# Linear attention: attention products and MLP products in runs of their own, ScalarE's moves first

**Trace summary.** One profiled execution on the slowest core, in us unless ns is written; L12 is line 12 of the kernel. 1 busy time (PEld: TensorE's weight loads), 2 busy tenths in 40 slices (PEclk: granted clock), 3 DMA queues, 4 the chain that ended last, 5 costly groups with the idle time before them and its releaser, 6 DMA issues. The chain is left out here.

```text
span 2789.5 us, 42839 instructions
## 1 busy us (share of the span) xinstructions
PE 2246.0 (81%) x15196; PEld 1529.7 (55%) x15196; DVE 1768.2 (63%) x4423; ACT 1388.1 (50%) x3630; POOL 718.1 (26%) x472
## 2 busy tenths in 40 slices
PE   5888887987988797897555888777776988689977
PEld 4666664663654464564335776243423766466647
DVE  5555555875964794794655664338355999447863
ACT  3444444763864584683621224554554765316750
POOL 0000001641640461461022431000010878041000
PEclk8999999989999998999767989798987999778986
DMA  1000002000100210110102320000001221100010
GB/s 54 13 13 13 13 1 73 21 20 19 24 17 5 81 25 12 24 28 4 47 9 54 74 53 18 11 11 3 6 11 33 87 72 53 64 10 1 2 64 16
DMA packets 79044, 80.94 MB, mean 29 GB/s; under 512 B 28624, under 2 KB 63952, under 8 KB 77808
## 3 DMA queue, kind: packets, MB, share of 16 engines
q1 hardware_dynamic: 78832, 78.19, 9.8%
HBM read 53.94 MB, written 8.52 MB: 22 GB/s over the span
## 5 line engine op out<-in xcount | busy, mean ns | idle before, releaser
L1016 ACT ACTIVATE window_s<-window_s,window_soft 128x128 f32<-128x128 f32 x512 | 197.8, 394 | 5.0 <-DVE window_soft L1179 5.0
L1094 POOL TENSOR_TENSOR window_pa<-window_pa,window_pb 128x1024 f32<-128x1024 f32 x64 | 151.5, 2366 | 152.3 <-DVE window_pb L1161 152.3
L1086 POOL TENSOR_TENSOR window_s<-window_s,window_soft 128x512 f32<-128x512 f32 x128 | 133.0, 1040 | 218.6 <-DVE window_soft L1116 218.4
L1179 DVE CUSTOM_DVE_ANT_0 window_s<-ps,window_mask,window_nrn 128x128 f32<-128x128 f32 x512 | 148.7, 347 | 46.7 <-PE ps L861 29.9
L3129 DVE TENSOR_TENSOR_SCAN mamba_bx<-ps,mamba_ab 128x256 f32<-128x256 f32 x256 | 154.6, 670 | 18.9 <-PE ps L2915 18.9
L824 PE MATMUL ps<-window_wa,window_sh 128*128 128x512 f32 x256 | 132.4, 643 | 41.6 <-DVE window_pb L1161 28.9
L417 PE MATMUL ps<-linattn_h,linattn_wb 128*128 128x512 f32 x192 | 107.5, 647 | 55.2 <-ACT linattn_h L494 55.2
L3299 ACT ACTIVATE rope_p<-ps,rope_mx 128x128 f32<-128x128 f32 (+1 forms) x256 | 104.3, 419 | 53.1 <-DVE rope_mx L3353 53.1
L2912 PE MATMUL ps<-mamba_m,mamba_xt 128*128 128x129 f32 x512 | 102.8, 283 | 29.6 <-ACT mamba_m L2987 20.6
L582 POOL TENSOR_TENSOR linattn_y<-linattn_y,linattn_wa 128x512 f32<-128x512 f32 x24 | 28.3, 1179 | 374.6 <-DVE linattn_xn L621 374.6
L83 PE MATMUL ps<-x,consts 128*128 128x512 f32 x120 | 78.4, 814 | 46.1 <-PEq L53 40.5
(11 more groups left out here) (607 smaller groups left out, 6243.3 us busy)
## 6 DMA issues: line engine op xcount, KB each, us to landing
mamba_cbr<-mamba_c SPq DMA_DIRECT2D x32, 512.0 KB, 3.6
window_vs<-window_vt SPq DMA_DIRECT2D x64, 128.0 KB, 2.3
delta_xi<-delta_x SPq DMA_DIRECT2D x16, 512.0 KB, 5.1
switch_w<-in_switch_w SPq DMA_DIRECT2D x4, 2048.0 KB, 10.0
window_wa<-in_window_wa SPq DMA_DIRECT2D x4, 1152.0 KB, 6.8
linattn_wb<-in_linattn_wb SPq DMA_DIRECT2D x6, 513.0 KB, 3.6
window_wb<-in_window_wb SPq DMA_DIRECT2D x4, 537.5 KB, 7.7
window_sh<-y SPq DMA_DIRECT2D x16, 128.0 KB, 2.2
```

The source lines that it names most:

```text
L1016: a = nc.scalar.activation(s[:, k % 2, e, c, :], s[:, k % 2, e, c, :], ACT.Exp, scale=-1.0, bias=soft[:, k % 2, e, 1, c:c + 1], accum_out= ...
L1086: nc.gpsimd.tensor_tensor(s[:, k % 2, e], s[:, k % 2, e], soft[:, k % 2, e, 3, :].unsqueeze(2).to_broadcast([P, QC, P]), ALU.mult)\
L1094: nc.gpsimd.tensor_tensor(own, own, pb[:, :, :, :].rearrange("p a h d -> p (a h d)"), ALU.add)\
L1179: v = nc.vector.tensor_tensor_reduce(s[:, k % 2, e, c, :], K.ps[:, B_S + e, toks(c, P)], mask[:, k % 2, :], nrn[:, k % 4, h:h + 1], 3e38, ...
```

**Old kernel.**

- median of 3 runs: 2787.95 us (2787.81 to 2790.35)
- the profiled execution: 2791.28 us
- its span: 2789.5 us
- TensorE busy: 2246.0 us (81%)
- VectorE busy: 1768.2 us (63%)
- ScalarE busy: 1388.1 us (50%)
- GpSimd busy: 718.1 us (26%)
- mean granted TensorE clock: 0.890

**Reference program.**

```python
# x: (b, t, 128), 8 heads of 16 features
h = layernorm(y, ln1_w, ln1_b)
q, k, v = h @ wq, h @ wk, h @ wv
q = softmax(q, axis=-1)                      # over the 16 features of a head
k = softmax(k, axis=-2)                      # over the tokens of a sequence
context = einsum('bhnd,bhne->bhde', k, v)
y = y + einsum('bhnd,bhde->bhne', q, context) @ wo + bo
h = layernorm(y, ln2_w, ln2_b)
y = y + leaky_relu(h @ w1, 0.01) @ w2        # 128 -> 512 -> 128
```

**Patch.** The order of three engines' instructions within a step is written anew. TensorE does its attention products one after the other, `contexts` ahead of `queries`, and the four hidden products behind them. ScalarE does the moves of keys, queries and the second norm before the `rstd` of the next unit, the weights' scaling before the exponentials, and the four `leaky` last. VectorE masks the context before the queries' maxima. Every instruction and every wait stays what it was.

```diff
@@ TensorE @@
                 if m:
                     turn(1, s - 2)
-                    hidden(s - 2, 0)
-                if a:
-                    queries(s)
-                if m:
-                    hidden(s - 2, 1)
                 if b:
                     contexts(s - 1)
                 if a:
+                    queries(s)
                     keys(s)
-                if m:
-                    hidden(s - 2, 2)
                 if b:
                     weigh(s - 1)
                 if a:
                     project_values(s)
-                if m:
-                    hidden(s - 2, 3)
                 if b:
                     project(s - 1)
+                if m:
+                    for c in range(CH):
+                        hidden(s - 2, c)
@@ ScalarE @@
                 if a:
                     move_h(0, s)
+                if b:
+                    move_keys(s - 1)
+                    move_queries(s - 1)
+                if m:
+                    move_h(1, s - 2)
                 if s + 1 < NJ:
                     first_rstd(s + 1)
                 if s + 1 < N:
                     rstd(0, s + 1)
                 if b:
-                    move_keys(s - 1)
-                    move_queries(s - 1)
-                if m:
-                    move_h(1, s - 2)
-                    leaky(s - 2, 0)
+                    scale_weights(s - 1)
                 if a:
                     query_exps(s)
-                if m:
-                    leaky(s - 2, 1)
-                if a:
                     key_exps(s)
-                if m:
-                    leaky(s - 2, 2)
-                if b:
-                    scale_weights(s - 1)
-                if a:
                     move_values(s)
                 if m:
-                    leaky(s - 2, 3)
+                    for c in range(CH):
+                        leaky(s - 2, c)
                 if b:
                     rstd(1, s - 1)
@@ VectorE @@
                 if s + 1 < N:
                     stats(0, s + 1)
+                if b:
+                    mask_context(s - 1)
                 if a:
                     query_shift(s)
                 if s + 1 < N:
                     normalise(0, s + 1)
-                if b:
-                    mask_context(s - 1)
                 if a:
                     key_max(s)
                     query_softmax(s)
```

**Forecast.** TensorE was taken to bound the stage. Steps 20 x 1.22 = 24.4, clock 8.8, start 5, end -0.2 - 1.3 + 0.3, given as 36.8 us, off the median 2787.95: 2751 us, range 2743 to 2761.

**After the run.** The kernel now needs 1.4% less time.

The changed kernel takes 2748.99 us (median of 4 runs, 2746.09 to 2750.52) against 2789.04 us (4 runs, 2787.81 to 2790.35). The ratio is 0.9855, with a 95% interval of 0.9838 to 0.9872: 40 us less, where 2751 and 37 us less were forecast. The span of the profiled execution went from 2789.5 to 2748.7 us.

The account below looks back on a forecast made before the run.

Parts of the forecast that it names:

- What bounds the kernel: TensorE bounds the stage with 20 equal steps (342.16 us), idling 2.33 us before `hidden(0)` for ScalarE's second layer-norm move.
- ScalarE's moves: ScalarE's moves ahead of the next unit's `rstd`: second norm 1.4 us earlier, worth about 1.4 us a step.
- Attention in one run: TensorE's attention products grouped: `project_values` idles 0.31 us for the queries' subtraction; the mask is done in time.
- The hidden run: Four grouped hidden products on two PSUM banks: 4.49 us until the output products, losing 0.9 us a step, without slack.
- The step: Each of the 20 equal steps goes from 16.67 to 15.45 us, 1.22 less; bounds 15.24 and 16.1.
- The clock: TensorE's clock no longer falls in six of the 20 steps: 8.8 us gained, bounds 0 and 8.8.
- The start: Steps 1 and 2, where the keys' copy waited for `first_rstd` and `rstd`: 5 us gained, bounds 1 and 8.
- The end: Last three steps of the stage: 0.2 and 1.3 us longer, then 0.3 us earlier.
- the clock didn't fall: Rival on TensorE's clock: falls in six steps as before, 2760 us, chance 0.10; in every step, about 2780, chance 0.03.
- `key_exps` moved forward by 2.8 us in the step: Answers the rival that ScalarE's key exponentials stay late, delaying `leaky` and output products: 2813 us, chance 0.05.
- the idle didn't merely move: Answers the rival that 2.5 us idle return before `project_values` and among hidden products: 2780 to 2788 us, chance 0.04.
- two banks don't suffice: Answers the rival that two PSUM banks hide the evacuation, hidden products taking 3.6 us: 2733 us, chance 0.05.

Follow-up runs that it names:

- experiment 1: Kernel before, with only ScalarE's `first_rstd` and `rstd` of the next unit put behind `move_h(1)`: 2747.58 us, ratio 0.985.
- Experiment 2: Changed kernel, but `first_rstd` and `rstd` of the next unit back ahead of ScalarE's moves: 2786.1 us, ratio 0.9992.
- experiment 4: Changed kernel, but `mask_context` back behind `query_shift` and `normalise` on VectorE: 2801.43 us, ratio 1.0042.
- experiment 6: Changed kernel, but `project` put behind the four hidden products on TensorE: 2748.6 us, ratio 0.9851.
- experiment 5: Changed kernel, but hidden products rotate through three PSUM banks in place of two: 2748.73 us, ratio 0.9849.
- Experiment 7: Kernel before, with eight products of constants added on TensorE in the idle ahead of `hidden(0)`: 2781.9 us, ratio 0.9963.
- experiment 3: Changed kernel, but hidden products spread among the attention products again, with ScalarE's order adapted and its moves still first: 2717.45 us, ratio 0.9744.

**Why the prediction was right.**

It named 36.8 us (its terms add up to 37.0); the spans differ by 40.8, of which 443.64 - 406.43 = 37.2 lie in this stage and 3.6 in later stages, inside the spread just shown. The mechanism was right. That the stage's sum is met within 0.4 us is in part luck, since the step's term was 1.4 us too large and the start's 1.65 too small. By its own steps:

- *What bounds the kernel.* Right, with one slip of reading: the "nine groups of 8 passes" are four such groups and five products to 512 columns of 2 long passes each. All take about 0.9 us, so the starts worked out from them stand.
- *ScalarE's moves.* Right in mechanism and size. Forecast M+5.65 for `contexts`, measured M+5.66; experiment 1 made of this part alone 15.30 us a step, for which the prediction had taken step 23 (15.24) as the model. Experiment 2 shows the converse: without it hardly anything is gained (1.6 us in this stage, and no difference clear of noise in the medians).
- *Attention in one run.* The wait for the queries' subtraction is there: `project_values` at M+9.20 for M+9.11, with 0.20 us of idle for 0.31. The mask was in time, and experiment 4 shows that it had to be.
- *The hidden run.* 4.44 us for 4.49, with `key_exps` at M+10.81 for 10.69 and `leaky(0)` at M+12.20 for 12.08. That there is no slack was forecast and experiment 6 shows it. On what the 0.9 us consist of the prediction said little: experiment 5 gives 0.15 to the two banks and 0.69 to the wait for the last `leaky`. The rule that it weighed, from the Trainium skill, Perfetto Trace Analysis, section Matmuls, is that independent groups should rotate through different PSUM banks. The traces agree with it inside the run, where a third bank gives the 0.15 us; it gives no more, because the output products still wait for the last evacuation.
- *The step.* 15.52 for 15.45: 31.8 us over the 20 steps, clock included, for 33.2. This term was 1.4 too large.
- *The clock.* 8.8 us counted, no fall in any of the 20 steps. Experiment 7 isolates it at 8.9.
- *The start.* The next M after step 2's hidden run was 57.10 for 63.75: 6.65 us, where 5 was taken within 1 to 8. This term was mis-sized by 1.65. The products at the lower clock were there, as the timeline of step 2 shows (8 passes in 1.91 us), but they ended about when VectorE was ready. `query_shift` began at 49.31, 7.3 us earlier than before, where 5.6 and 2 were counted; `project_values` still idled 0.17 us for the queries' subtraction, and from `weigh` on they ran at full clock, so they cost nearly nothing where 1.5 to 2 us were taken off:

```profile
44.27 1.12 PE L349 MATMUL ps<-consts,linattn_xn 128*128 128x128 f32 x4 [3.04 <-DVE linattn_xn L610]
...
46.88 1.91 PE L358 MATMUL ps<-linattn_wa,linattn_h 128*128 128x128 f32 x8
...
50.00 0.61 PE L400 MATMUL ps<-linattn_wa,linattn_ctx 128*128 128x128 f32 x4
...
52.66 3.75 PE L417 MATMUL ps<-linattn_h,linattn_wb 128*128 128x512 f32 x8
```

- *The end.* Step 23 +0.22, step 24 +1.40, step 25 -0.36 (10.09 for 10.45): -1.26 for -1.2.

The rivals: the clock didn't fall; `key_exps` moved forward by 2.8 us in the step; the idle didn't merely move; two banks don't suffice. The range of 2743 to 2761 is narrower than its three bounds taken together (2740 to 2768), and the prediction doesn't say how it came from them; the result lies inside either.

The rule against the change is from the Trainium skill, Perfetto Trace Analysis, section Optimization Strategy: where the most-contended engine changes over time, interleaving those regimes may help. Its condition isn't met here as it stands, since TensorE is the busiest engine in every step before and after (294.65 and 291.63 us in the 20 steps). But its advice points the right way, though not enough to turn the sign: with the same early moves, the interleaved order of experiment 3 takes 14.01 us a step and the grouped one 15.52. The prediction put the price of grouping at 0.2 us a step, against the old interleaving (15.30 in experiment 1, so measured 0.22); against a good interleaving it is 1.51. It didn't ask for the best order with the moves first. The change's gain is thus that of one move within ScalarE's edit, the late `rstd`. The rest of the new order gave back 6.1 us in this stage (406.43 against 400.30 in experiment 1).

**What to carry to other kernels.**

In an engine that works through its queue in order, look for a small instruction that waits for another engine and stands ahead of work that is ready: here two instructions of 0.5 us together held three moves, and with them TensorE, for 1.4 us in each step. When such a wait is gone, spread independent products over the remaining hand-overs and don't collect them in one run: a run behind the last hand-over exposes its own last evacuation. Walking one step through by the durations of the old trace, from release to release, gave every start in the new step within 0.2 us; it is worth doing for each candidate order before one is chosen.

**What was unexpected of the hardware.**

Idle of TensorE that repeats in every step brought the clock down in some steps only: behind 2.33 us in 6 of 20 steps (the kernel before), behind 2.00 us in 3 of 20 (experiment 4), and in none of 20 behind 1.18 us (experiment 2), 0.97 us (experiment 1) or 0.54 us (experiment 7). A fall cost 1.4 to 1.7 us. In the kernel before, the product right behind the idle was slow; in experiment 4 it was the third group behind it. Only for the 2.33 us does a run show that the idle is the cause (experiment 7); for the 2.00 us it is argued. Sixteen added passes of useless work in each such gap made the kernel 0.37% faster (0.9963). Why one gap of a kind brings a fall and its neighbour, with the same work around it, does not, was not found out; nor which stages make up the 8.5 us of spread in the rest of the program.
